# Gathers at an even pace, paired turns, spaced events, and first-layer sums kept in a product tile

## What was changed

- Gathers. Before, the last ten couples of half 0 were asked for 20 units ahead of their stretch, and the first ten of half 1 every six units from unit 22, mixed with them. After, from unit 6 on one couple is asked for every five units, half 0 first and then half 1, one feature at a time.
- Turns. From couple 12 of half 0 on, and for all of half 1, two couples are turned together: four transposes into the whole of `abank` and one ScalarE copy of 512 columns.
- Events. An event is placed so that none stands within three units of another, where there is room; first-layer events of half 0 are four units apart.
- Units. A ScalarE unit never follows another directly, none is among the last 14 units (12 before), and more of the last units are forced to TensorE's sums.
- The end. The parts, their copies and the identity products go. From 13 units before the end the units use two of the three `upsum` tiles; the third holds the four running sums of the first layer, into which each group's four products go when the group is ready. The bias is added by the last activation. `zT` has one more room.

```diff
@@ -31,13 +31,16 @@
 
 TURN_BACK = 6
 TURNS_BACK = [0, 0, 0, 0, 0, 0, 0, 0, 2, 2, 4, 4]
-
-
-GATHER_FIRST, GATHER_AHEAD, GATHER_OTHER, GATHER_STEP = 10, 20, 22, 6
-
-NO_SCALAR = 12
-
-LATE_UNITS = 14
+PAIRED_FROM = 12
+
+
+GATHER_FIRST, GATHER_FROM, GATHER_STEP = 10, 6, 5
+
+APART, LAYER_STEP = 3, 4
+
+NO_SCALAR = 14
...
@@ -76,14 +79,14 @@
                     add(s=s, n=n, by="T", m=m)
                     continue
                 at = [x for x in SHARES if x[0] <= len(units)][-1][1:]
-                last = n == N // 2 - 1 and m + 8 > many - 4
+                last = n == N // 2 - 1 and (s == 1 or m + 8 > many - 4)
                 if last or owed["T"] + at[0] >= 1:
                     add(s=s, n=n, by="T", m=m)
                     add(s=s, n=n, by="T", m=m + 2)
                 else:
                     for c in range(2):
                         at = [x for x in SHARES if x[0] <= len(units)][-1][1:]
-                        may = [by for by, share in zip("SVH", at[1:]) if share > 0 and (by != "S" or len(units) < total - NO_SCALAR)]
+                        may = [by for by, share in zip("SVH", at[1:]) if share > 0 and (by != "S" or len(units) < total - NO_SCALAR and units[-1]["by"] != "S")]
                         by = max(may, key=lambda by: owed[by])
                         add(s=s, n=n, by=by, m=m, c=2 * s + c)
             stretches[-1]["end"] = len(units)
...
     assert 2 * E == P and BB == 4 and 2 * PB == BANK and N % 4 == 0 and dense_ctx.shape[1] == DENSE and M1 == 4 and M2 == 2
 
...
@@ -204,64 +207,57 @@
             return max(summed_at[u] for u in members(s, g))
         return max(u + {"S": S_LAG + 5, "V": V_LAG + 3, "H": H_LAG + 2}[units[u]["by"]] for u in members(s, g))
 
-    early = [g for g in range(G[1]) if group_end(1, g) <= NU - LATE_UNITS]
-    late = sorted([g for g in range(G[1]) if g not in early], key=lambda g: group_end(1, g))
-    assert late[-1] == counts[1][0] - 1
-
 
     bank_at = {}
     taken = set()
 
-    def place(u, what, step=1):
-        while u in taken:
-            u += 1
-        taken.add(u)
-        bank_at.setdefault(min(u, NU), []).append(what)
-        return u + step
-
+    def place(u, what, step=APART, down=False):
+        apart = APART
+        at = u
+        while any(x in taken for x in range(at - apart + 1, at + apart)):
+            at += -1 if down else 1
+            if down and at < u - APART:
+                at, apart = u, apart - 1
+        taken.add(at)
+        bank_at.setdefault(min(at, NU), []).append(what)
+        return at + step
+
+
+    turn_of = {}
     for q in range(1, NQ):
-        n = stretches[q]["n"]
+        s, n = stretches[q]["s"], stretches[q]["n"]
         at = stretches[q]["first"]
-        back = TURNS_BACK[q] if q < len(TURNS_BACK) else TURN_BACK
-        at -= back
-        if n == 0 and stretches[q]["s"] == 1:
-            at = stretches[q + 1]["first"] - TURN_BACK - 2
-        if not back:
-
-            bank_at.setdefault(at, []).append(("x", stretches[q]["s"], n))
-            taken.add(at)
-        else:
-            place(at, ("x", stretches[q]["s"], n))
+        if s == 1 or n >= PAIRED_FROM:
+            if n % 2 == 0:
+                turn_of[(s, n)] = turn_of[(s, n + 1)] = ("xx", s, n)
+                place(min(at, stretches[q + 1]["first"] - 1) - TURN_BACK - (2 if s == 1 and n < 6 else 0), ("xx", s, n), down=True)
+            continue
+        turn_of[(s, n)] = ("x", s, n)
+        at -= TURNS_BACK[n]
+
+        bank_at.setdefault(at, []).append(("x", s, n))
+        taken.add(at)
+    turn_of[(0, 0)] = ("x", 0, 0)
     after = 0
     for g in sorted(range(counts[0][0], G[0]), key=lambda g: group_end(0, g)):
         after = place(max(after, group_end(0, g) + 1), ("group", 0, g))
     after = max(after, max(group_end(0, g) for g in range(G[0])) + 2)
     for m in range(M1):
-        after = place(after, ("layer1", 0, m), 3)
+        after = place(after, ("layer1", 0, m), LAYER_STEP)
     reload_after = after
     for m in range(M2):
-        after = place(after, ("layer2", 0, m), 3)
+        after = place(after, ("layer2", 0, m))
     after = place(after, ("layer3", 0, 0))
-
-    assert reload_after < min(group_end(1, g) for g in range(G[1]) if g >= ROOMS)
 
     def room(s, g):
         return g if s == 0 else (G[0] + g) % (max(G) + ROOMS)
 
     after = 0
-    for g in sorted([g for g in early if g >= counts[1][0]], key=lambda g: group_end(1, g)):
+    for g in sorted(range(counts[1][0], G[1]), key=lambda g: group_end(1, g)):
         after = place(max(after, group_end(1, g) + 1), ("group", 1, g))
-    after = max([after] + [group_end(1, g) + 2 for g in early])
-    for m in range(M1):
-        after = place(after, ("part", 1, m), 2)
-    assert after < NU
-    for g in sorted([g for g in late if g >= counts[1][0]], key=lambda g: group_end(1, g)):
-        if max(after, group_end(1, g)) < NU - 1:
-            after = place(max(after, group_end(1, g)), ("group", 1, g))
-            assert after < NU
+        assert after - APART < NU
     bank_order = [("x", 0, 0)] + [e for u in range(NU + 1) for e in bank_at.get(u, [])]
     bank_count = {e: x + 1 for x, e in enumerate(bank_order)}
-    in_the_end = [g for g in late if g >= counts[1][0] and ("group", 1, g) not in bank_count]
     emptied_at = {}
     for s in range(HALVES):
         for g in range(counts[s][0]):
...
+
+    for g in range(ROOMS, G[1]):
+        assert g < counts[1][0] and group_end(1, g) > reload_after or g >= counts[1][0] and (
+            [u for u in bank_at if ("group", 1, g) in bank_at[u]][0] >= reload_after)
+
+
+    LAST = NU - LAST_UNITS
+    take_at = {}
+    after = LAST + 1
+    for g in sorted(range(G[1]), key=lambda g: group_end(1, g) if g < counts[1][0] else max(u for u in bank_at if ("group", 1, g) in bank_at[u])):
+        if g != counts[1][0] - 1:
+            at = max(after, 2 + (group_end(1, g) if g < counts[1][0] else max(u for u in bank_at if ("group", 1, g) in bank_at[u])))
+            take_at.setdefault(min(at, NU), []).append(g)
+            after = at + 2
+    first_taken = take_at[min(take_at)][0]
+
+    def tile(u):
+        return upsum[u % U_TILES if u < LAST else (LAST + 1 + (u - LAST) % 2) % U_TILES]
+
+    def tile_before(u):
+        return u - U_TILES if u < LAST else u - 2
+
     reduce_at = {}
     for u in range(NU):
         if units[u]["by"] in "VH":
...
 
     gather_at = {}
-    for q in range(NQ):
-        s, n = stretches[q]["s"], stretches[q]["n"]
-        if s == 0 and n >= GATHER_FIRST or s == 1:
-            at = stretches[q]["first"] - GATHER_AHEAD
-            if s == 1 and n < GATHER_FIRST:
-                at = GATHER_OTHER + GATHER_STEP * n
-            assert at <= stretches[q]["first"] - GATHER_AHEAD
-            gather_at.setdefault(max(at, 0), []).append((s, n))
+    at = GATHER_FROM
+    for s, n in [(0, n) for n in range(GATHER_FIRST, NC)] + [(1, n) for n in range(NC)]:
+        for x in range(2):
+            gather_at.setdefault(at + x * GATHER_STEP // 2, []).append((s, 2 * n + x))
+        assert at + GATHER_STEP < [u for u in bank_at if turn_of[(s, n)] in bank_at[u]][0]
+        at += GATHER_STEP
 
     with ExitStack() as ctx:
         def sb(name, shape, dt=F32):
...
 
+        def h1_home(m):
+            return upsum[LAST % U_TILES][:, m // 2, m % 2 * PB:(m % 2 + 1) * PB]
+
         def slot(u):
...
 
-            def gather(s, n):
-                for f in (2 * n, 2 * n + 1):
-                    for c in range(s * PER, (s + 1) * PER):
-                        pool.indirect_dma_start(
-                            emb[:, c, f, :], None, tables[f],
-                            bass.IndirectOffsetOnAxis(ap=rows_id[:, c, f:f + 1].bitcast(U32), axis=0),
-                        ).then_inc(gathered[s][n], 16)
+            def gather(s, f):
+                for c in range(s * PER, (s + 1) * PER):
+                    pool.indirect_dma_start(
+                        emb[:, c, f, :], None, tables[f],
+                        bass.IndirectOffsetOnAxis(ap=rows_id[:, c, f:f + 1].bitcast(U32), axis=0),
+                    ).then_inc(gathered[s][f // 2], 16)
 
             for n in range(GATHER_FIRST):
                 if n >= 2 and n % 2 == 0:
 
                     pool.wait_ge(gathered[0][n - 1], 16 * 2 * PER)
-                gather(0, n)
+                gather(0, 2 * n)
+                gather(0, 2 * n + 1)
             for u in range(NU):
-                for s, n in gather_at.get(u, []):
-
-                    if u:
-                        pool.wait_ge(multiplied, u)
-                    gather(s, n)
+                for s, f in gather_at.get(u, []):
+
+                    pool.wait_ge(multiplied, u)
+                    gather(s, f)
                 if units[u]["by"] == "H":
 
                     pool.wait_ge(multiplied, u + 1)
...
-            def turn_x(s, n):
-                pe.wait_ge(gathered[s][n], 16 * 2 * PER)
+            def turn_x(s, n, many):
```

(128 more changed lines are left out.)

## What the kernel has to compute

```python
e = stack([tbl_f[ids[:, f]] for f in range(40)], axis=1)   # (512, 40, 64)
# all 780 pairs i < j, param (64, 780, 64):
z = einsum('bie,fie,bif->bi', e[:, rowidx], param, e[:, colidx])
h = concatenate([z, dense_ctx], axis=1)                    # (512, 796)
h = maximum(h @ W_top1 + b_top1, 0.0)                      # 512 wide
h = maximum(h @ W_top2 + b_top2, 0.0)                      # 256 wide
y = h @ W_top3                                             # (512, 1)
```

## Where the time went without the edit

| what | before |
|---|---|
| median of three runs | 404.1 us |
| the profiled execution | 402.76 us |
| its span | 401.0 us |
| TensorE busy | 326.9 us (82%) |
| VectorE busy | 259.2 us (65%) |
| ScalarE busy | 263.6 us (66%) |
| GpSimd busy | 212.8 us (53%) |
| mean granted clock of TensorE | 0.945 |
| chain that ended last | PE 31%, ACT 29%, POOL 21%, issue 9%, DVE 5%, DMA 5% |
| gathers, L410 | 160, 946 ns each |
| ScalarE sums, L683 | 992 activations of 241 ns, each with a read of 188 ns |

### Profiler output for the unedited kernel

The page is one execution under the profiler, slowest core; times in us unless marked ns, Lnnn a source line. Parts: engine busy times, 40 slices in busy tenths (PEclk is TensorE's granted clock), DMA queues, the critical chain, the costliest instruction groups (busy, mean ns, idle before and its releaser), DMA issues.

```text
span 401.0 us, 7213 instructions
## 1 busy us (share of the span) xinstructions
PE 326.9 (82%) x2152; PEld 160.0 (40%) x2152; DVE 259.2 (65%) x273; ACT 263.6 (66%) x2057; POOL 212.8 (53%) x214
## 2 busy tenths in 40 slices
PE   0258829959976889969899869879999999599967
PEld 0122305424423343425545435324444434256535
DVE  0113846958775878889763454729999998645820
ACT  1000876766969596997860574989999999845002
POOL 6666677887788788782105513346665553211300
PEclk9999988987989898999999989969999999889989
DMA  3222583532514342310042225423444331000000
GB/s 72 38 68 61 135 314 92 175 114 71 173 29 138 118 138 52 127 28 14 2 122 66 63 67 206 140 85 101 125 163 167 109 98 71 1 0 2 0 2 0
DMA packets 12937, 35.59 MB, mean 89 GB/s; under 512 B 4705, under 2 KB 5985, under 8 KB 11618
## 3 DMA queue, kind: packets, MB, share of 16 engines
q1 hardware_dynamic: 7778, 29.88, 22.4%
q0 software_dynamic: 5120, 5.25, 6.4%
HBM read 35.12 MB, written 0.00 MB: 88 GB/s over the span
## 4 chain that ended last, share of the span: by engine, by line
PE 31%; ACT 29%; POOL 21%; issue 9%; DVE 5%; DMA 5%; DVEq 0%
ACT prod L683 27%; POOL emb L410 18%; PE upsum L562 8%; PE abank L469 6%; PE zbank L514 5%; PE upsum L557 4%; DMA emb<-tbl,rows_id 4%; DVE prod L647 4%; POOL prod L430 3%; PE abank L448 1%; ACT xT L662 1%; PE upsum L526 1%; PE abank L494 1%; PE upsum L598 1%; DVE z L621 1%
## 5 line engine op out<-in xcount | busy, mean ns | idle before, releaser
L683 ACT ACTIVATE prod<-prod 128x64 f32<-128x64 f32 x992 | 236.8, 241 | 4.4 <-DVE prod L647 4.4
L410 POOL DMA_INDIRECT emb<-tbl,rows_id x160 | 151.4, 946 | 84.5 <-issue 42.0
L683 ACT ACTIVATION_READ_ACCUMULATOR prod<-prod 128x1 f32 x992 | 186.2, 188 | 0.0
L647 DVE TENSOR_TENSOR prod<-upsum,emb 128x1024 f32<-128x1024 f32 x112 | 132.5, 1220 | 50.3 <-PE upsum L562 50.2
L562 PE MATMUL upsum<-w,xT 64*128 64x512 f32 x448 | 127.3, 665 | 12.1 <-DVE prod L647 11.0
L430 POOL TENSOR_TENSOR prod<-prod 128x512 f32<-128x512 f32 x48 | 60.7, 1273 | 78.9 <-DVE prod L647 78.6
L647 DVE TENSOR_TENSOR prod<-upsum,xT 128x1024 f32<-128x1024 f32 x68 | 80.8, 1219 | 27.0 <-PE upsum L557 25.2
L557 PE MATMUL upsum<-xT,w 64*128 64x256 f32 x544 | 76.2, 405 | 4.7 <-DVE prod L647 3.8
L557 PEld LDWEIGHTS upsum<-xT,w 64*128 64x128 f32 x544 | 52.3, 195 | 32.9 <-issue 15.0
L562 PEld LDWEIGHTS upsum<-w,xT 64*128 64x128 f32 x448 | 39.5, 196 | 57.9 <-DVE prod L647 29.4
L514 PE MATMUL zbank<-prod,sel 128*32 128x256 f32 x664 | 53.1, 411 | 0.5 <-ACT zT L664 0.5
(11 more groups left out here) (46 smaller groups left out, 138.0 us busy)
## 6 DMA issues: line engine op xcount, KB each, us to landing
w<-W_top SPq DMA_DIRECT2D x2, 1792.0 KB, 8.7
emb<-tbl,rows_id POOLq DMA_INDIRECT x160, 2.5
w<-param SPq DMA_DIRECT2D x2, 1248.0 KB, 6.2
w<-param SPq DMA_DIRECT2D x2, 1152.0 KB, 5.1
w<-param SPq DMA_DIRECT2D x2, 1120.0 KB, 5.2
w<-param SPq DMA_DIRECT2D x2, 1024.0 KB, 4.8
w<-param SPq DMA_DIRECT2D x2, 992.0 KB, 4.7
w<-param SPq DMA_DIRECT2D x2, 896.0 KB, 4.4
```

Source lines behind the costliest of these rows:

```text
L410: pool.indirect_dma_start(emb[:, c, f, :], None, tables[f], bass.IndirectOffsetOnAxis(ap=rows_id[:, c, f:f + 1].bitcast(U32), axis=0),).th ...
L647: dve.tensor_tensor(to.rearrange("p (h q) -> p h q", h=2), t[:], f.broadcast_to([P, 2, BANK]), ALU.mult).then_inc(multiplied, 1)
L683: last = act.activation(ring[:, x * E:(x + 1) * E], ring[:, x * E:(x + 1) * E], ACT.Copy, accum_out=z_view(u)[:, x:x + 1])
```

## On the chip

Change in run time: -11.9%.

The kernel takes 357.4 us, median of ten runs (352.7 to 359.3), where the kernel before took 404.1 us. The ratio is 0.8806, 95% interval 0.8767 to 0.8845; it leaves out the slowest of these runs and so answers to 355.9 us (0.8806 x 404.1), not to the median of all ten. The profiled execution of after has a span of 350.5 us, among its shortest, so that a difference of some us between the spans of two single traces shows nothing.

What follows compares the result with a forecast made beforehand. Gathers were taken to bound the kernel until about 60 us, then stalls, the largest GpSimd. From 404.1 us it took off 16 (gathers), 6 (spacing, pairing, ScalarE's runs), 4 (change of halves) and 4 (end): 374 us, range 356 to 393.

Steps and rivals of the forecast that it cites:

- Gathers: GpSimd up to 175 us: half 1's gathers stand ahead of half 0's and the halving adds; reordering and spacing gains 16 us.
- Events: Spacing, paired turns and no two ScalarE units in a row: 6 us; around the change of halves: 4 us.
- The end: Kernel's end: parts' copies and identity products go, last group alone multiplies, 4 products in place of 16; gains 4 us.
- The 7.3 us wait: TensorE's wait for a gather between 60 and 175 us, counted among the waits of which 16 us were taken.
- The 19.5 us: VectorE's waits for halving adds between 60 and 175 us, counted among the waits of which 16 us were taken.
- GpSimd would have room: At one couple in five units, GpSimd has 5 us of gathers in 7 to 9 us.
- ScalarE's runs: Runs of sums such as the 11.46 us one; shorter waits behind them were part of a 6 us gain.
- the change of halves: Around the passage from half 0 to half 1, a gain of 4 us.
- 1.9 us a unit: Pace after about 60 us: the other 180 units and the tower take the remaining 341 us.
- a tie to two tiles: Last 13 units: two tiles in place of three tie TensorE to VectorE; half a microsecond more each in the slower case.
- the full 1.3 us a unit: Pace that won't be reached, as no TensorE work is removed except at the end.
- The way to 408 us: Slower case: paired turns wait for gathers, ScalarE's work stays, two tiles tie engines, new gather waits at units 30 to 60; slower 0.06.

## Afterwards

### Why the prediction was wrong in its size

**The main cause.** GpSimd held up VectorE in the first half. With the new order and pace of the gathers alone the kernel took 381.1 us, 23.0 under the 404.1 of before; with the old gathers put back into the finished kernel it took 389.4, 32.0 over the 357.4 of after. (Part of the 32.0 is something else: with the old gathers TensorE also stood still for 20.6 us in five waits, as a paired turn needs both of its couples and the second came late.) Before, the couples of the second half, which no unit below 100 needs, were asked for from unit 22 on between those of the first half. A gather takes GpSimd 1.25 us with its gap and a halving add 1.28. The 17 couples (68 gathers) and 15 adds asked for between units 20 and 76 come to 104 us by these prices, an estimate. That stretch took 93.6 us, in which GpSimd stood still for 0.3 us in all beside its gaps: it got 62 gathers and 13 adds done and fell behind with the rest. The next view has units 20 to 100 of the kernel before, of the one with the new gathers alone and of the one after: us of the stretch, busy us (instructions) of PE, PEld, DVE, ACT and POOL, granted clock, DMA share, GB/s.

```profile
72.68:204.05 131.37, 111.61 (x800) 52.26 (x800) 102.95 (x105) 103.92 (x839) 90.73 (x90) 0.94 0.29 87
72.24:180.40 108.16, 103.59 (x800) 50.51 (x800) 101.77 (x106) 103.22 (x839) 87.13 (x86) 1.00 0.35 104
73.25:180.06 106.81, 103.28 (x811) 50.70 (x808) 104.07 (x110) 90.00 (x717) 89.82 (x88) 1.00 0.35 105
```

VectorE has 102 to 104 us of work in all three, 1.3 us a unit. Its idle time there was 28.4 us before, 6.4 with the new gathers alone and 2.7 after. After, GpSimd's work comes to 6.7 us in five units, or 1.34 us a unit (four gathers and some 1.3 adds, an estimate), and units 30 to 80 took 1.32 us each, where before they took 1.68: both engines are full, but VectorE waits only 0.2 us for GpSimd. The same 20 couples are now asked for at units 6 to 103, where it had been 5 to 76. The Trainium skill, "DMA: Bandwidth & Descriptors", section "SWDGE vs HWDGE vs iDMA", says that for a transfer issued from GpSimd a core of that engine computes the descriptors before a DMA engine moves anything. The traces agree: each gather holds GpSimd for 944 ns and its transfer follows, 2.5 us from issue to landing.

**Gathers: right cause, too small.** The prediction gave this 16 us, taking that only part of 19.5 us of waits for halving adds and 7.3 us for a gather lay on the path. The 7.3 us wait was not the change's to remove: it ends at 60 us, in both kernels. The 19.5 us were too few, as they are only the waits put down to GpSimd's adds: VectorE's whole idle time between units 20 and 100 was 28.4 us, and the new gathers alone took 22.0 us from it. The prediction also said that at one couple in five units GpSimd would have room, 5 us of gathers in 7 to 9; it left out the adds, and GpSimd had no room.

**Events: the step that failed.** Of the 10 us forecast here, 6 were for spacing, paired turns and an end to ScalarE's runs, and 4 for the change of halves, which is unit 100. With new gathers and new end, and the events where they were, the kernel took 374.2 us; with the events three units apart where there was room 367.7, with two couples a turn as well 353.8. The places and the number of the events so brought 20.4 us together. ScalarE's rule on top gave 357.4, no gain. It was the 4 us that were far off: units 100 to 150 took 97.8 us with the events where they were and 84.3 in the kernel after, 13.5 less, and units 180 to 190 went from 21.1 to 15.4. Units 100 to 130 alone took 72.5 us before, 2.4 us a unit; the prediction's 1.9 us a unit was a mean over 180 units and hid it. The chain of the kernel before there (L469 first layer, L562 products of a unit, L668 ScalarE's copy of a first-layer result, L683 sums, L662 copy of a turned couple):

```profile
218.09 3.20 PE abank L469 x13
221.29 0.23 PE upsum L562
221.54 0.47 ACT h L668
222.02 3.81 ACT prod L683 x32
225.83 0.27 ACT xT L662
226.15 3.27 PE abank L469 x13
...
229.67 0.47 ACT h L668
230.14 7.64 ACT prod L683 x64
237.78 0.28 ACT xT L662
238.10 4.95 PE abank L469 x13
```

One bank serves turns and layers. TensorE fills it with the seven products of a first-layer event (most of them the row of x13), and ScalarE waits for them (its waits for the first layer between 175 and 280 us come to 19.0 us in four). Then ScalarE copies, does one or two units of sums, and only then empties the turn that stands behind, and TensorE, which works in its own fixed order, can't fill the bank before that. The two take turns at standing still: from 218.1 to 243.1 us the chain is almost nothing but one and then the other. Thirteen events stood between units 104 and 125. After, the seven of the tower stand at units 113 to 146, and from unit 91 to the end there are 23 events where single turns make 33. The chain of the kernel after over the same work (L489 first layer, L700 sums, L590 and L595 products of units):

```profile
195.59 3.20 PE abank L489 x13
198.78 1.73 PE upsum L595 x8
...
209.77 3.20 PE abank L489 x13
213.69 7.64 ACT prod L700 x64
221.69 7.64 ACT prod L700 x64
229.86 3.27 PE abank L489 x13
233.34 0.86 PE upsum L590 x7
```

Of the four first-layer events the first and the last are followed by products of units. Behind the second and the third the chain still runs through two units of sums each, but TensorE stood still for ScalarE only once, for 1.8 us, where before it was twice, 5.0 us in all. So the taking of turns is shorter and not gone. Spacing alone mostly moved the loss: units 100 to 130 fell from 72.4 to 44.4 us and the rest rose by 22 us. It took fewer events to keep the gain.

**ScalarE's runs: wrong.** The prediction counted on shorter waits since no ScalarE unit follows another directly. With that rule taken out of the finished kernel, and ScalarE's busy time back at 260.0 us, the time was 353.8 us (ratio 0.8758, 0.8725 to 0.8790) beside 357.4 (0.8806, 0.8767 to 0.8845). Where every couple is turned by itself the rule does help: 363.2 us with it, 367.7 without. So the pairing and the rule partly do the same work, and the pairing is worth 13.9 us without the rule but 5.8 (363.2 to 357.4) with it. These times fit that a long run of sums costs only where an event waits behind it; no run tests that alone.

**The end: right, a little small.** It was given 4 us. With the old end the span went on for 18.4 us after the last product, with the new one 9.8. The units around the place of the parts, 180 to 190, gained 4.3 us and the last nine lost 5.3, and the time fell by 6.9 us (381.1 to 374.2). Before, the chain of the tail was (L577 the identity products, L469 the first layer):

```profile
385.48 1.15 PE abank L577 x2
386.63 1.71 PE upsum L577 x4
...
390.61 1.13 PE abank L469 x4
391.74 2.60 PE upsum L469 x12
```

and after (L545 sums on TensorE, L489 the first layer):

```profile
339.12 2.35 PE zbank L545 x40
341.93 1.99 PE upsum L489 x8
```

The identity products are gone and the last group's products take 1.99 us in place of 1.13 + 2.60. The prediction set 4 products against 16; by these rows, with two instructions a product, it is 4 against 8. The prediction feared a tie to two tiles, and the last nine units do take longer, 21.3 us after and 16.0 before. But the first layer's products now stand among them and TensorE sums all nine (five of them before), and no run tells these three apart.

**The floor: reached in stretches.** The prediction said that the full 1.3 us a unit won't be reached, since hardly any work of TensorE is removed. Over units 20 to 199 it holds, 1.49 us a unit after and 1.73 before. But units 30 to 80 went at 1.32 us and units 150 to 180 at 1.33. One thing it left out is TensorE's clock, which was lower where TensorE had stood still. In the kernel before, the row of x13 first-layer instructions took 3.20 us at 218.09 and 4.95 at 238.10, after TensorE had stood still for 3.54 us; and at 350 us it came out of a gap at a lower clock (the same columns as above):

```profile
218.10:221.30 3.20, 3.20 (x15) 2.59 (x17) 1.22 (x1) 0.00 (x0) 0.00 (x0) 1.00 0.00 0
238.10:243.05 4.95, 4.95 (x16) 3.89 (x17) 0.00 (x0) 0.00 (x0) 0.00 (x0) 0.66 0.00 0
345.00:350.00 5.00, 1.02 (x6) 0.47 (x6) 2.46 (x3) 4.16 (x35) 1.25 (x1) 0.74 0.01 2
350.00:355.00 5.00, 5.00 (x25) 2.10 (x26) 1.82 (x2) 0.32 (x1) 0.00 (x0) 0.58 0.00 0
```

A granted clock of 0.58 is near 1.2 of 2.4 GHz, the lower of the two levels. With the gaps filled the clock was 1.00 in every stretch of 20 us after 80 us, and with 40 more instructions TensorE's busy time fell from 326.9 to 306.6 us.

**Sum.** Forecast 16 + 10 + 4 = 30 us; measured, in the order in which the runs add the parts, 23.0 (gathers) + 6.9 (end) + 6.5 (spacing) + 13.9 (pairs) - 3.6 (ScalarE's rule, not told from zero) = 46.7. In another order the shares differ: taken out last, the gathers are worth 32.0 and the pairs 5.8. Of the 16.7 us beyond the forecast, 7.0 are the gathers, 6.8 the events with ScalarE's rule (16.8 against 10) and 2.9 the end. The direction and the largest cause were right, but the 16 us had been taken as a part of some waits, and the other terms stood without a working; 374 us was 17 too high. The range was 356 to 393: the median of 357.4 lies at its very bottom, and the 355.9 us that the ratio gives (0.8806 x 404.1) just below it. The way to 408 us that the prediction set against itself, with new waits for gathers between units 30 and 60, did not come: TensorE's waits for gathers before turns are 28.4 us after and 27.3 before, and after 61 us neither kernel has one.

### What to carry to other kernels

For an engine that works in program order, count its work per step of the loop from durations (gathers times interval plus adds) and set that against the pace of the others. What it costs is the whole idle time of the engine that could otherwise be full; the waits that the profile puts down to it were less here (19.5 us of 28.4). Work that is wanted late must not stand ahead of work that is wanted soon. Where one bank is handed between two engines, each handing over can cost the longest piece of work that the emptying engine has queued between two events: make the events fewer first and spread them second, since spreading alone moves the loss to a later stretch. Look at progress per unit through the trace, not at busy shares of the whole span, to find such a stretch.

### What the runs showed of the hardware

- GpSimd was full after (16.25 to 17.13 us of every 20 between 60 and 180 us, with gaps of 0.3 us between gathers), and VectorE waited 0.2 us for it. At the same busy share before, VectorE waited 19.5 us.
- That a gather seems short in the rows of GpSimd does not mean that its data has come: the Trainium skill, "Perfetto Trace Analysis", section "DMA Instruction — SWDGE (GPSIMD)", says that the profiler's end of such an instruction is the end of descriptor generation, not of the movement. The traces agree: the gather of 0.94 us at 51.67 us in the kernel after is followed by a transfer that ends at 59.8.
- The clock was lower after gaps. In the run with the new gathers alone, 200 to 220 us had TensorE busy 14.95 us at a granted clock of 0.83, after 180 to 200 us at 1.00, and the row of x13 first-layer instructions took 6.03 us there, behind a gap of 3.54 us, where it took 3.20 at a granted clock of 1.00; no stretch after 80 us in the kernel after is under 1.00.
